# Linear attention: phi from the product's PSUM bank, ACT making the negative part, and the qkv product one turn later

### What does this kernel compute?

```python
_phi = lambda x: jax.nn.elu(x) + 1.0
q, k, v = _phi(ln(x) @ Wq.T + bq), _phi(ln(x) @ Wk.T + bk), ln(x) @ Wv.T + bv    # per head
scores = where(tril, q @ k.T, 0)              # in chunks of 128 tokens
num = scores @ v + q @ S                      # S: sum of k v^T of the chunks before
den = sum(q * (cumsum(k) + z))                # z: sum of k of the chunks before
out = (num / den) @ Wo.T + bo
```

### What does the change do?

ACT now writes falls = max(-y, 0), then v, then exps = exp(-falls), which waits for falls; DVE makes phi = max(y, 0) + exps straight from bank 1. The bank is therefore free for the next product only when phi is done, and the qkv product waits for phi_ready instead of a_exps. The product's lag on PE goes from 11 to 12, and DVE's make_phi goes from the seventh place of a turn to the first, with its lag of 13 unchanged.

```diff
-        exps, relus = sb("exps", [P, 2, 2 * P]), sb("relus", [P, 2, 2 * P])
+        exps, falls = sb("exps", [P, 2, 2 * P]), sb("falls", [P, 2, 2 * P])
...
                 def product_qkv(i, u):
                     q, k = u // QUAD, u % QUAD
                     pe.wait_ge(a_ln_t, i + 1)
-                    wait(pe, a_exps, i)
+                    wait(pe, phi_ready, i)
...
-                staggered(pe, TILES, CHUNK_TILES, [(15, turn_q), (15, sums), (20, turn_att), (10, turn_ln), (11, product_qkv),
+                staggered(pe, TILES, CHUNK_TILES, [(15, turn_q), (15, sums), (20, turn_att), (10, turn_ln), (12, product_qkv),
                                                    (15, add_state), (18, read_state), (21, product_o)])
...
                 def elu_parts(i, u):
                     act_e.wait_ge(qkv_done, i + 1)
                     wait(act_e, phi_ready, i - 1)
-                    act_e.activation(exps[:, u % 2, :], psum[:, 1, 0:2 * P], ACT.Exp)
-                    act_e.activation(relus[:, u % 2, :], psum[:, 1, 0:2 * P], ACT.Relu)
+                    act_e.activation(falls[:, u % 2, :], psum[:, 1, 0:2 * P], ACT.Relu, scale=-1.0).then_inc(a_falls, 1)
                     wait(act_e, state_done, i - 3)
                     wait(act_e, kv_ready, i - 3)
                     act_e.activation(v_one[:, u % 4, :].rearrange("p (h e) -> p h e", h=HEADS)[:, :, 0:HD],
-                                     psum[:, 1, 2 * P:3 * P].rearrange("p (h d) -> p h d", h=HEADS), ACT.Copy).then_inc(a_exps, 1)
+                                     psum[:, 1, 2 * P:3 * P].rearrange("p (h d) -> p h d", h=HEADS), ACT.Copy)
+                    act_e.wait_ge(a_falls, i + 1)
+                    act_e.activation(exps[:, u % 2, :], falls[:, u % 2, :], ACT.Exp, scale=-1.0).then_inc(a_exps, 1)
...
-                    dve.scalar_tensor_tensor(out=phi[:, u % 4, :], in0=exps[:, u % 2, :], scalar=1.0, in1=relus[:, u % 2, :],
-                                             op0=ALU.min, op1=ALU.add).then_inc(phi_ready, 1)
+                    dve.scalar_tensor_tensor(out=phi[:, u % 4, :], in0=psum[:, 1, 0:2 * P], scalar=0.0, in1=exps[:, u % 2, :],
+                                             op0=ALU.max, op1=ALU.add).then_inc(phi_ready, 1)
...
-                staggered(dve, TILES, CHUNK_TILES, [(18, reduce_sums), (0, statistics), (16, read_sums), (19, add_inter),
-                                                    (16, keep_state), (19, invert), (13, make_phi), (22, add_x), (19, divide),
+                staggered(dve, TILES, CHUNK_TILES, [(13, make_phi), (18, reduce_sums), (0, statistics), (16, read_sums), (19, add_inter),
+                                                    (16, keep_state), (19, invert), (22, add_x), (19, divide),
                                                     (9, reciprocals), (1, aggregate)])
```

More of the change, by code:

```diff
@@ L242, in build @@
             sem("a_turned"), sem("a_ln_t"), sem("qkv_done"), sem("a_shift"), sem("halved"))
+        a_falls = sem("a_falls")
         a_exps, phi_ready, kv_ready, bo_added = sem("a_exps"), sem("phi_ready"), sem("kv_ready"), sem("bo_added")
```

### What does the profiler show before the change?

One profiled execution on the slowest core, in us unless ns is written; L12 is line 12 of the kernel. 1 busy time (PEld: TensorE's weight loads), 2 busy tenths in 40 slices (PEclk: granted clock), 3 DMA queues, 4 the chain that ended last, 5 costly groups with the idle time before them and its releaser, 6 DMA issues. The chain is left out here.

```text
span 1601.0 us, 36034 instructions
## 1 busy us (share of the span) xinstructions
PE 1279.8 (80%) x9368; PEld 1119.3 (70%) x9369; DVE 995.3 (62%) x2956; ACT 862.9 (54%) x2779; POOL 938.5 (59%) x973
## 2 busy tenths in 40 slices
PE   5724999999999945798888766913999999999934
PEld 4712999999999934455555445911999999999934
DVE  4699444444444446699999997699444444444456
ACT  4645555555555555544444323836555556555554
POOL 4301677777776622698888655501677777776622
PEclk8855999999999977799999997955999999999977
DMA  6510111111111152000000000200111111111165
GB/s 180 181 50 10 43 45 45 43 45 45 43 45 45 39 156 68 1 1 0 0 0 0 1 1 14 93 0 6 42 45 45 45 46 45 45 46 45 40 187 140
DMA packets 83287, 78.88 MB, mean 49 GB/s; under 512 B 11425, under 2 KB 72481, under 8 KB 82849
## 3 DMA queue, kind: packets, MB, share of 16 engines
q1 hardware_dynamic: 65824, 42.04, 9.0%
q0 software_dynamic: 17408, 36.24, 7.7%
HBM read 47.28 MB, written 30.97 MB: 49 GB/s over the span
## 5 line engine op out<-in xcount | busy, mean ns | idle before, releaser
L1021 DVE TENSOR_TENSOR act_t<-silu,psum 128x512 f32<-128x512 f32 x272 | 186.6, 686 | 289.7 <-ACT silu L601 289.0
L742 POOL DMA_INDIRECT out_dram<-slot_out,scatter_now x272 | 269.5, 991 | 165.9 <-DVE slot_out L1026 77.8
L735 POOL DMA_INDIRECT slot_h<-h_dram,gather_now x272 | 273.8, 1007 | 87.7 <-issue 66.6
L408 PE MATMUL psum<-slot_ht,ln 128*128 128x128 f32 x2176 | 298.9, 281 | 17.3 <-DVE ln L1002 13.0
L408 PEld LDWEIGHTS psum<-slot_ht,ln 128*128 128x128 f32 x2176 | 265.6, 192 | 33.6 <-DVE ln L1002 32.9
L411 PE MATMUL psum<-slot_ht,ln_t 128*128 128x128 f32 x2176 | 289.1, 276 | 0.0
L419 PE MATMUL psum<-w_down,act_t 128*128 x2176 | 287.6, 275 | 1.3 <-DVE act_t L1021 1.3
L411 PEld LDWEIGHTS psum<-slot_ht,ln_t 128*128 128x128 f32 x2176 | 266.5, 193 | 0.0
L419 PEld LDWEIGHTS psum<-w_down,act_t 128*128 128x128 f32 x2176 | 264.8, 192 | 1.6 <-issue 1.6
L601 ACT ACTIVATE silu<-psum 128x512 f32<-128x512 f32 x272 | 161.7, 594 | 177.4 <-PE psum L411 177.4
L1002 DVE COPY ln<-w_gate 128x512 f32 x272 | 115.1, 424 | 132.1 <-PE psum L411 126.1
(11 more groups left out here) (182 smaller groups left out, 2121.4 us busy)
## 6 DMA issues: line engine op xcount, KB each, us to landing
wide<-out_dram SPq DMA_DIRECT2D x64, 264.0 KB, 3.2
h_dram<-h SPq DMA_DIRECT2D x32, 256.0 KB, 2.3
slot_h<-h_dram,gather_now POOLq DMA_INDIRECT x272, 2.5
out_dram<-slot_out,scatter_now POOLq DMA_INDIRECT x272, 2.3
out_x<-x SPq DMA_DIRECT2D x16, 256.0 KB, 2.8
w_gate<-in_wg SPq DMA_DIRECT2D x1, 2048.0 KB, 8.0
w_up<-in_wu SPq DMA_DIRECT2D x1, 2048.0 KB, 12.5
w_down<-in_wd SPq DMA_DIRECT2D x1, 2048.0 KB, 16.9
```

The costliest lines, as they stand in the source:

```text
L408: pe.matmul(psum[:, 1 + u % 2, c * P:(c + 1) * P], gate_now[:, u % 2, c * P:(c + 1) * P], slot_ht[:, u % 2, :], start=True, stop=True)
L735: pool.indirect_dma_start(out=slot_h[:, u % 4, :], out_offset=None, in_=h_dram[:, :], in_offset=bass.IndirectOffsetOnAxis(ap=gather_now[:, ...
L742: pool.indirect_dma_start(out=out_dram[:, :], out_offset=bass.IndirectOffsetOnAxis(ap=scatter_now[:, u:u + 1], axis=0), in_=slot_out[:, u ...
L1021: dve.tensor_tensor(act_t[:, u % 2, :], silu[:, u % 2, :], psum[:, 3 + u % 2, :], ALU.mult).then_inc(act_done, 1)
```

### How long did it take before?

| what | before |
|---|---|
| time, median of 3 runs | 1607.69 us (1592.56 to 1608.76) |
| the profiled execution's own time | 1602.89 us |
| its span in the trace | 1601.0 us |
| busy in 800 to 840 us (40 us) | PE 33.58, DVE 39.68, ACT 18.19, POOL 33.31 us |
| the same in 920 to 960 us | PE 25.77, DVE 38.82, ACT 10.52, POOL 24.20 us |
| phi instructions touching 800 to 840 / 840 to 880 / 880 to 920 / 920 to 960 us | 9 / 9 / 7 / 7 |
| granted TensorE clock in the first and the second two of these stretches | 1.00 / 0.96 of full speed |
| one ScalarE table load (Sqrt or Exp) | 1.283 us, four of each in 760 to 960 us |

### What was expected?

The prediction took a closed loop through DVE, PE and ACT to bound attention turns: +113 us over 64 turns, some 20 off for late turns, +10 for Exp table loads. It forecast 1703 us, range 1655 to 1745.

### What happened to the run time?

Run time went up by 8.4%.

The time went from 1605.97 us (median of 4 runs) to 1738.2 us (median of 4, 1732.98 to 1739.94): ratio 1.0836, 95% interval 1.077 to 1.0902. The profiled execution took 1739.23 us, its span is 1737.5 us.

What follows compares the result with a forecast made beforehand.

Steps and rivals of the forecast that it cites:

- Phi at about 0.4 us: DVE's phi in attention turns: 0.4 us for 1.26, giving up to 0.85 us a turn, 54 us in 64.
- The ring: Attention turns: reads, PE's product, ACT's pieces, phi, reduction and statistics close a loop, 6.4 us for 4.64, +113 us.
- One link: On PE in each turn: the turning of ln waits for add_x, near the end of DVE's turn; about 0.25 us.
- The Exp table load within the ring: ACT's Exp table now loads inside the loop, eight times 1.28 us, +10 us.
- the sum: The loop's links in an attention turn, added from rows of the kernel before: 6.4 us for 4.64.
- 20 off for turns that were long before: Late attention turns are longer already (7 phis in 40 us), which takes off some 20 us.
- The other side: Attention: PE gets ahead enough that the product isn't last in the loop; about 1555 us; faster by over 1%: 3%.

### Why was the prediction right in its direction and short of one term?

**The main cause is the order, shown by runs both ways.** The change puts the qkv product one turn later on TensorE and phi at the head of VectorE's turn. Thereby the product, ScalarE's three pieces, phi, the reads and the sums depend on one another in a ring that each turn must go round once. With the product's lag alone put back to 11, the new kernel takes 1576.49 us, 2% less than the kernel before (1608.5 us on the same chip) instead of 8% more. With phi alone put back to the seventh place it takes 1606.13 us, the time of the kernel before. So it needs both moves to close the long ring. With both moves and nothing else, the old kernel takes 1726.42 us: 118 of the 130 us by which the new kernel's 1738.2 stand above 1608.5. VectorE's wait for ScalarE ahead of phi was 70.8 us in 200 us of the new kernel, 68.3 us in the old kernel with the new order, and 2.9 us with the lag put back.

**Phi at about 0.4 us once one operand lies in PSUM: right.** It takes 0.42 us in place of 1.26. That the old one waited inside the instruction for the halving on GpSimd (POOL in the rows) also holds. These are rows of the old kernel: its first phi, a halving with the phi beside it, and the division behind them.

```profile
647.00 0.42 DVE L1095 SCALAR_TENSOR_TENSOR phi<-exps,relus 128x256 f32<-128x256 f32 x1 [3.92 <-ACT v_one L671]
...
824.66 1.40 POOL L777 TENSOR_TENSOR wide<-wide 128x576 f32<-128x576 f32 x1
...
825.09 1.25 DVE L1095 SCALAR_TENSOR_TENSOR phi<-exps,relus 128x256 f32<-128x256 f32 x1
...
826.47 0.27 DVE L1138 TENSOR_TENSOR att<-intra,recip_den 128x128 f32<-128x128 f32 x1
```

The phi of 1.25 us ends 0.28 us behind the halving (826.34 and 826.06 us). The first phi, made when GpSimd had nothing to do yet, took 0.42 us with the same two SBUF operands, and in the old kernel with the new order one took 0.43 us where GpSimd stood idle. The Trainium skill, SBUF — State Buffer, section "SBUF: two separate sides", tells of a port pair that either a VectorE instruction with two SBUF inputs or a GpSimd instruction that reads SBUF holds exclusively, for a whole instruction; the trace agrees, 0.42 us against 1.26. Most of the wait only moved: the division, which also reads two SBUF tiles, took 0.28 us in the old kernel's turns of 4.64 us and takes 0.98 in the new one, where the halving now runs under it. In the new kernel that costs nothing that shows, since VectorE waits for ScalarE's exps ahead of phi anyway.

**The ring, forecast at 6.4 us a turn for 4.64: right in all links but one, and 0.3 us too long.** Taken from the new trace, start of the reads to turning att is 2.70 us (2.72 forecast), from there to the turning of ln 0.11 (0.25), to the product's end 1.09 (1.17), to phi 1.00 (0.95), phi to the reduction 0.34 (0.4), reduction and statistics 0.88 (0.9): 6.12 us, and turns of 6.04 to 6.12 us are what the trace has at full clock. The handovers had been taken too long, by some 20 us over 64 turns. One link is not there: the turning of ln was to wait for the addition to x, late in VectorE's turn; that addition ends at 847.32 us, and TensorE turns ln at 847.91 us without a gap behind the sums and att, so the ring passes through the sums.

**The Exp table load within the ring, eight times 1.28 us or 10 us: right, and a little low.** A turn with it takes 7.53 us instead of 6.04, in one of eight turns: about 12 us in 64.

**The step that failed: the sum had no term for TensorE's clock.** Its links were read from rows at a granted clock of 1.00 and taken to stay so. In the kernel before, TensorE had one wait of 0.60 us in a steady turn, at a granted clock of 1.00. In the new kernel it waits twice in every turn, for the reads (mostly 0.87 us) and for the kept ln_t (0.88 to 2.37), and its granted clock in 40 us stretches is 0.83 to 0.87; in the turns concerned the sums take 3.9 to 4.21 us in place of 2.20, and, as TensorE lies on the ring, the turn takes 7.7 to 8.9 us in place of 6.04. With three matmuls that nobody needs put into each of two places of a turn, the clock was 1.00 and the time 1680.16 us: 58 us that the sum did not have. The Trainium skill, TensorE: Matmul & The Clock Gate, section "HAM oscillation — how this bites in real kernels", describes matmul bursts parted by waits that lose the full clock again and again; the trace agrees that the clock is lost again and again, with turns of 6.04 and of 7.7 us in alternation. The waits differ from the page's example: they are for VectorE and ScalarE and not for a DMA, and shorter, 0.87 to 2.37 us.

**Why 1703 us was then only 35 us short: by luck.** At full clock, with the added matmuls, the new kernel stands 72 us above the old one (1680.2 against 1608.5), where the prediction's terms made 103 (113 for the ring, 10 for the table, 20 off for turns that were long before) and its figure of 1703 took 95 of them, without saying where the other 8 went. These 23 us too many offset part of the 58 that were missing.

**The other side, phi's saving whole at 1555 us if the product were not last in the ring.** That describes the kernel with the lag put back; there the gain is 32 us and not 53. Of the 0.87 us that phi lost in that kernel's turns of 4.30 us (0.39 for 1.26), 0.70 came back in the division, 0.98 us for 0.28. VectorE has no gap in these turns, and the division ends 0.14 us behind GpSimd's halving, so the wait for GpSimd has moved from phi into the division. In turns where the division begins before the halving, as at 824.40 and 824.50 us, the division takes 0.28 to 0.47 us and the turn 3.75 to 3.83. What the product's wait for phi (13.6 us in all) adds to this was not measured apart.

### What carries over to other kernels?

When engines run lists of steps by turns, write down for each dependence how many turns lie between its two ends, and look for chains that come back to their start within one turn: a turn is at least as long as such a chain, however cheap its links have become. Move a step only with its lag counted: here the cheaper phi, at the head of VectorE's turn, was worth 2% with the lag left alone, and the same kernel cost 8% with one turn of slack taken away. Look too where the wait goes that an instruction loses: here most of it went into the division. And where a ring through TensorE gets gaps, reckon its links at the lower clock too: with the two waits in each turn the rows measured before at a granted clock of 1.00 ran at 0.83 to 0.87.

### What did the runs show of the hardware?

Useless matmuls made a kernel faster: six per turn in TensorE's waits brought the granted clock from between 0.83 and 0.87 to 1.00 and took 58 us off, without shortening the turns that had run at full clock (6.04 us in both). And an automatic table load (its row bears the line of the function that needs it) stands directly ahead of that function, and here it did not start before the function's data were there: in the old kernel with the new order one began at 844.20 us, after 4.59 us of idle time ended by the product, although ScalarE had nothing else to do, and the other three between 760 and 960 us waited 2.86 to 4.60 us in the same way. So its 1.28 us lay on the path there.
